# Two-layer block for eight batches: a second-layer loop with the next batch's scores beside the shifted scores, and the router's logits on the first expert product

## The chip, the cores and the metric
One core of a Trainium2 chip. The metric is the device time of one execution in microseconds; lower is better. Engines are called TensorE (PE, its weight loads PEld), VectorE (DVE), ScalarE (ACT), GpSimd (POOL) and SyncE (SP, which here only issues DMAs).

## What is computed
A residual stream x of 8 batches x 128 rows x 256 passes two layers, each a cross-attention and a feed-forward:

```python
x = x + jnp.tanh(g_xattn[0]) * _L0_xattn_ref(_layernorm(x, axis=-1), ctx_1024, L0_xattn_Wq, L0_xattn_Wk, L0_xattn_Wv, L0_xattn_Wo, L0_xattn_gq, L0_xattn_gk)
x = x + jnp.tanh(g_ffn[0]) * _L0_ffn_ref(_layernorm(x, axis=-1), L0_ffn_W_up, L0_ffn_W_gate, L0_ffn_W_down)
x = x + jnp.tanh(g_xattn[1]) * _L1_xattn_ref(_layernorm(x, axis=-1), ctx_1024, fside_BxSx2_0, fside_BxSx2_0, L1_xattn_Wq, L1_xattn_Wkv, L1_xattn_Wout, L1_xattn_bout)
x = x + jnp.tanh(g_ffn[1]) * _L1_ffn_ref(_layernorm(x, axis=-1), L1_ffn_gate_w, L1_ffn_w_gate, L1_ffn_w_up, L1_ffn_w_down)
```

Layer 0 has 16 heads of 128 and a ternary feed-forward of 1024. Layer 1, which the change is about, has 32 heads of 8 with a rotary position term and a softmax over 128 context rows, and then 8 experts of width 176. A softmax over `x @ gate_w.T` picks two experts for each row; all eight are computed and weighted, the others with zero:

```python
logits = x @ gate_w.T
...
top_w, sel = jax.lax.top_k(probs, TOP_K)
...
h = jax.nn.silu(g) * u
out = jnp.einsum('tef,efd->td', h * w_te[:, :, None], w_down)
```

## The kernel before
Everything stays on the chip; a batch of 128 rows is one tile of 128 partitions. Each engine has its own instruction list, written by hand, and waits on semaphores (`wait_ge`) for the others. An engine runs its list in order, so what stands behind a waiting instruction waits too. A float32 product is three matmuls (high by high, low, low by high; `three`, lines 1542 to 1544), so each operand is split: ScalarE copies the high half, VectorE subtracts to get the low half.

The three parts of the program are `layer0_step` for eight batches, `between_layers` (end of layer 0 for batches 6 and 7, start of layer 1 for batch 0), and `layer1_step` for i = 1 to 8. What one batch needs in layer 1:

- normed rows turned (`c_turn`), queries, keys and values (`c_project`, saved by ScalarE in `c_save`, three copies), the rotation (`rope`, two operations on 256 and two on 512 elements a partition), high and low parts stacked (`c_stack`, `stack_los`) into SQ and SK, both turned (`t1`) into QT1 and KT1;
- the scores in 8 groups of 4 heads (`score_group`), only to find each row's maximum (`max_group`, line 1199); the maximum is split in three parts (`split_max`), written into SQ and turned once more (`t2`, saved in QT2);
- the shifted scores, transposed, with the maximum already subtracted, in 8 groups (`shifted_group`), exponentials on ScalarE (`exp_group`, line 721), values and row sums in 8 groups (`av_group`), turned back (`back_turn`), divided (`attn_norm`, into On), turned (`ot2_turn`), multiplied by Wout (`attn_out`), added (`residual`, with the statistics of the norm; GpSimd takes the reciprocal root), normed (`d_norm`), turned (`d_turn`, saved by `d_inputs`);
- the router: `logits`, 8 columns, then `winners` and `first_weight` on VectorE with an exponential on ScalarE (`route`) and `weights` on GpSimd, which end in the tile w_te;
- the experts in 4 chunks of two: `expert_gate`, `expert_up` (6 matmuls of 352 columns each), tanh on ScalarE (`tanh_chunk`), `hidden` on VectorE (gate activation, then times w_te and up), `hidden_turn`, split by `ht_hi2` and `ht_lo2`, and `down`; `d_out` adds.

In turn i the loop has three batches under way: the experts of batch i - 1, the shifted scores, values and output of batch i, and queries, keys, `t1`, scores, maximum and `t2` of batch i + 1. The eight accumulator banks are shared. Scores and shifted scores take turns in the same two banks, sa and sb, so the scores of batch i + 1 stand at the end of the turn, after `attn_norm(i)` has read both; a group may be written when the group two before it has been read. `m1` serves turns, queries and logits, `m2` keys and values and the turned stacks. The last entries of a turn are `d_turn(i)`, two score groups, `down(i - 1, 3)`, `logits(i)` and `t2(i + 1)`.

## Time and profile before

| | |
|---|---|
| time, median of 3 runs | 641.84 us (640.85 to 645.65) |
| the profiled execution: its time | 640.07 us |
| its span | 638.2 us |
| mean granted clock | 0.949 of 2.4 GHz |
| TensorE busy | 558.7 us, 88% of the span |
| VectorE busy | 464.0 us, 73% |
| ScalarE busy | 293.3 us, 46% |
| GpSimd busy | 170.3 us, 27% |

The profile is of one execution. Layer 0 takes the first 336 us, `between_layers` runs to about 392, the loop of layer 1 from there to the end. Busy shares are means over parts with different limits. In a timeline, the number ahead of the engine is the duration, the one ahead of that the start, and a bracket gives the idle time before and what ended it. A granted clock of 1.00 is 2.4 GHz, of 0.50 it is 1.2 GHz.

### The profile page before, as it was taken

The numbers are of one execution on the slowest core, as the hardware profiler recorded it, in microseconds if no ns is written. First come the engines' busy times: TensorE is split into PE (matmuls) and PEld (weight loads), VectorE is DVE, ScalarE is ACT, GpSimd is POOL, SyncE is SP. The second block draws the span as 40 slices with busy tenths as digits, with TensorE's granted clock in tenths as the row PEclk, the third lists the DMA queues.
The fourth block names the chain that finished last, engine by engine and source line by source line (L and its number), as shares of the span: only waits on it lengthen the run. The fifth ranks groups of instructions, "written<-read, shape, count | busy, mean of one in ns | idle before, by whom it ended". The sixth has DMA issues, their size and how long they took to land.

```text
span 638.2 us, 11912 instructions
## 1 busy us (share of the span) xinstructions
PE 558.7 (88%) x4254; PEld 466.6 (73%) x4254; DVE 464.0 (73%) x988; ACT 293.3 (46%) x558; POOL 170.3 (27%) x303
## 2 busy tenths in 40 slices
PE   3678798999999999999888667899898989899987
PEld 2567687888888888888767445687777777777786
DVE  3798978778788787887988657784848584848454
ACT  4675444445454554545645352516252625343322
POOL 3674423344334343442442002011010101010000
PEclk9899889999999999999999895989899998989799
DMA  8900100000000000001413000000000000000000
GB/s 291 342 2 11 57 1 2 1 1 1 2 0 0 0 0 0 0 0 51 137 47 91 1 1 2 1 9 2 10 1 9 3 9 2 1 10 2 9 9 9
DMA packets 17053, 17.92 MB, mean 28 GB/s; under 512 B 2800, under 2 KB 14192, under 8 KB 17008
## 3 DMA queue, kind: packets, MB, share of 16 engines
q1 hardware_dynamic: 16576, 16.73, 8.4%
q8 instruction: 28, 0.46, 0.3%
q10 hardware_dynamic: 432, 0.59, 0.3%
q14 instruction: 17, 0.14, 0.1%
HBM read 16.27 MB, written 1.05 MB: 27 GB/s over the span
## 4 chain that ended last, share of the span: by engine, by line
PE 50%; DVE 29%; issue 10%; POOL 6%; ACT 4%; DMA 1%; DVEq 0%; SPq 0%; POOLq 0%; ACTq 0%
PE bank L1542 9%; PE bank L1548 9%; PE bank L1543 8%; PE bank L1544 8%; DVE Mx L1199 4%; POOL rs L460 3%; PE bank L1642 3%; PE bank L1814 3%; PE bank L1797 2%; PE bank L1673 2%; PE bank L1609 2%; DVE Ks L1059 2%; DVE ss L1027 1%; PE bank L1620 1%; DVE rsum L1071 1%
## 5 line engine op out<-in xcount | busy, mean ns | idle before, releaser
L460 POOL TENSOR_TENSOR rs<-rs,neg_half 128x4 f32<-128x4 f32 x64 | 65.5, 1023 | 5.0
L427 POOL TENSOR_TENSOR var<-mv,eps 128x1 f32<-128x1 f32 x32 | 6.3, 195 | 203.6 <-DVE mv L1252 192.5
L1542 PE MATMUL bank<-W1h,xfT 128*128 128x352 f32 (+1 forms) x144 | 55.1, 382 | 2.1 <-DVE QKT L1291 1.1
L721 ACT ACTIVATE V<-bank 128x512 f32<-128x512 f32 x64 | 38.4, 602 | 36.7 <-PE bank L1797 36.0
L470 POOL TENSOR_TENSOR Pr<-Pr,rinv 128x512 f32<-128x512 f32 x32 | 34.2, 1070 | 64.7 <-DVE rinv L1074 64.7
L1543 PE MATMUL bank<-W1l,xfT 128*128 128x352 f32 (+1 forms) x144 | 49.9, 347 | 0.0
L1544 PE MATMUL bank<-W1h,xfT 128*128 128x352 f32 (+1 forms) x144 | 49.6, 345 | 0.0
L1199 DVE TENSOR_REDUCE Mx<-bank 128x4 f32<-128x512 f32 x64 | 42.3, 683 | 8.4 <-PE bank L1782 8.4
L636 ACT ACTIVATE Pr<-Pr 128x512 f32<-128x512 f32 x32 | 20.2, 632 | 60.4 <-DVE Pr L1049 60.4
L458 POOL TENSOR_TENSOR rs<-ss,p_eps 128x4 f32<-128x4 f32 x64 | 12.8, 200 | 114.5 <-DVE ss L1027 114.5
L1542 PE MATMUL bank<-Woh,OTh 128*128 128x256 f32 x128 | 38.6, 301 | 2.3 <-DVE OTl L1065 2.3
L1291 DVE SCALAR_TENSOR_TENSOR QKT<-QKT,bank 128x352 f32<-128x352 f32 x32 | 16.5, 517 | 31.9 <-ACT QKT L750 31.7
L1542 PE MATMUL bank<-W1h,xaT 128*128 128x512 f32 (+1 forms) x80 | 34.4, 430 | 5.9 <-DVE W1l L923 3.6
L1642 PE MATMUL bank<-T,xfT 128*128 128x512 f32 x128 | 37.2, 416 | 2.1 <-DVE H L1099 1.5
L1609 PEld LDWEIGHTS bank<-QKT 128*128 128x128 f32 x256 | 33.3, 191 | 6.2 <-issue 3.6
L1609 PE MATMUL bank<-QKT 128*128 128x128 f32 x256 | 33.8, 275 | 2.8 <-DVE H L1106 2.8
L1543 PE MATMUL bank<-Wol,OTh 128*128 128x256 f32 x128 | 35.8, 280 | 0.0
L1542 PEld LDWEIGHTS bank<-W1h,xfT 128*128 128x128 f32 x144 | 31.3, 218 | 6.1 <-DVE Wol L1135 1.1
L1544 PE MATMUL bank<-Woh,OTl 128*128 128x256 f32 x128 | 35.7, 279 | 0.0
L1620 PE MATMUL bank<-PT,V 128*128 128x128 f32 x256 | 33.8, 275 | 0.9 <-DVE PT L1118 0.9
L608 ACT ACTIVATE Qs<-bank 128x512 f32<-128x512 f32 x32 | 19.1, 598 | 30.8 <-PE bank L1544 30.8
L1620 PEld LDWEIGHTS bank<-PT,V 128*128 128x128 f32 x256 | 31.6, 191 | 1.7 <-DVE PT L1118 1.1
(211 smaller groups left out, 1682.2 us busy)
## 6 DMA issues: line engine op xcount, KB each, us to landing
W1raw<-in_Wq SPq DMA_DIRECT2D x9, 256.0 KB, 6.0
Woraw<-in_Wo SPq DMA_DIRECT2D x4, 512.0 KB
W1raw<-in_e_gate SPq DMA_DIRECT2D x8, 176.0 KB, 2.5
W1raw<-in_e_up SPq DMA_DIRECT2D x8, 176.0 KB, 3.1
stage<-in_WuT SPq DMA_DIRECT2D x1, 1024.0 KB
stage<-in_WgT SPq DMA_DIRECT2D x1, 1024.0 KB
stage<-in_WdT SPq DMA_DIRECT2D x1, 1024.0 KB
out_x<-X SPq DMA_DIRECT2D x8, 128.0 KB, 1.7
```

The costliest lines, as they stand in the source:

```text
L460: e.tensor_tensor(rs[:, cols], rs[:, cols], neg_half[:, cols], ALU.pow).then_inc(rs_done, 1)
L470: e.tensor_tensor(Pr[:, :, :], Pr[:, :, :], rinv[:, :].unsqueeze(2).to_broadcast([P, HG, P]), ALU.mult).then_inc(norm_done, 1)
L636: e.activation(Pr[:, :, :], Pr[:, :, :], ACT.Exp, scale=float(P) ** 0.5).then_inc(exp_done, 1)
L721: e.activation(E2[:, j % 4, :], s_banks[j % 2][:, :], ACT.Exp, scale=float(D1) ** -0.5)\
L1199: e.tensor_reduce(Mx[:, a:a + HG * (HG - 1) + 1:HG], max_banks(b)[j % 2][:, :] .rearrange("p (h k) -> p h k", h=HG), AX.X, ALU.max).then_i ...
L1542: e.matmul(out, lh, rh, start=start, stop=False)
L1543: e.matmul(out, lh, rl, start=False, stop=False)
L1544: return e.matmul(out, ll, rh, start=False, stop=stop)
L1548: ins = e.transpose(out_bank[:, k * P:(k + 1) * P], src(k), ident[:, :])
L1609: ins = e.matmul(s_bank[:, cols], QT[:, h % 2, cols], KTr[:, h % 2, cols], start=True, stop=True)
L1620: ins = e.matmul(o_bank[:, cols], V[:, h, cols], PT[:, cols], start=True, stop=True)
L1642: ins = e.matmul(out[:, :], xfT[:, part, kt * P:(kt + 1) * P], w, start=(kt == 0 and part == 0), stop=(kt == KT - 1 and part == 1))
```

## The change
The loop of layer 1 gets one stage more. Turn i now holds the experts of batch i - 1, shifted scores, values and output of batch i, scores, maximum and `t2` of batch i + 1, and norm, queries, keys and `t1` of batch i + 2 (its statistics even of i + 3). So `between_layers` also does scores and maximum of batch 1 and queries, keys and `t1` of batch 2. For this:

- shifted scores use only bank sa and wait for the exponentials of the group before; scores of batches 1 to 7 use only bank sb and wait for the maximum of the group before. Group k of the scores takes heads `k ^ 2`, so that it lies in another strip of 32 rows than the shifted group beside it;
- `back_turn` goes to m2 and sa, and `attn_norm` is done half by half; SQ, KT1 and Vn have a second copy, On a tile of its own;
- `logits` is gone: the 8 columns of the router's weights lie behind the first gate chunk, and `winners` reads them from the gate bank once ScalarE's tanh has read it (`g_tanh`); the second gate product waits for that;
- `hidden` is cut in `gate_act` and the rest;
- the lists of each engine are written anew, group by group in the order in which a reader would tell the turn.

The core of the diff (of the lists of `layer1_step` only lines of the new side stand here, in this order ScalarE's start, VectorE's start and end, TensorE's whole; the hunk behind `score_group` is `shifted_group`):

```diff
-        def max_banks(b):
-
-            return (m1, m2) if is_step(b, 0) else s_banks
+        def score_place(b, k):
+
+            if b == 0:
+                return k, s_banks[k % 2]
+            return k ^ 2, sb_bank
 
...
             def exp_group(b, j):
                 e.wait_ge(st_done, SG * b + j + 1)
                 wait_ge(e, av_done, SG * b + j - 3)
-                e.activation(E2[:, j % 4, :], s_banks[j % 2][:, :], ACT.Exp, scale=float(D1) ** -0.5)\
+                e.activation(E2[:, j % 4, :], sa_bank[:, :], ACT.Exp, scale=float(D1) ** -0.5)\
                  .then_inc(e_done, 1)
...
+            def layer1_step(i, cur, nxt, frt, far):
                 if cur:
                     exp_group(i, 0)
+                if frt:
+                    c_inputs(i + 2)
                 if cur:
                     exp_group(i, 1)
+                if frt:
+                    c_save(i + 2)
+                tanh_chunk(i - 1, 0)
+                if cur:
                     exp_group(i, 2)
                     exp_group(i, 3)
+                route(i - 1)
+                tanh_chunk(i - 1, 1)
+                if cur:
                     exp_group(i, 4)
...
             def winners(b):
 
                 n = 7 * b
-                e.wait_ge(route_done, b + 1)
-                e.tensor_copy(lg[:, :], m1[:, D:D + EX]).then_inc(route_step, 1)
+                e.wait_ge(g_tanh, 4 * b + 1)
...
-            def hidden(b, c):
+            def gate_act(b, c):
                 cols = slice(c * 2 * CH, (c + 1) * 2 * CH)
                 n = 4 * b + c
                 e.wait_ge(g_tanh, n + 1)
                 e.scalar_tensor_tensor(out=H2[:, cols], in0=H2[:, cols], scalar=1.0, in1=g_bank[:, 0:2 * CH],
                                        op0=ALU.add, op1=ALU.mult).then_inc(g_act, 1)
+
+            def hidden(b, c):
+                n = 4 * b + c
                 e.wait_ge(g_act, n + 1)
...
+            def layer1_step(i, cur, nxt, frt, far):
+                if nxt:
+                    max_group(i + 1, 0)
+                if frt:
+                    c_inputs(i + 2)
+                if nxt:
+                    max_group(i + 1, 1)
+                winners(i - 1)
+                gate_act(i - 1, 0)
+                if nxt:
+                    max_group(i + 1, 2)
                 split_lo(i, 1, 3)
+                if frt:
+                    rope(i + 2)
+                first_weight(i - 1)
+                if nxt:
+                    max_group(i + 1, 3)
+                gate_act(i - 1, 1)
+                hidden(i - 1, 0)
                 split_lo(i, 1, 4)
+                if frt:
+                    rope_sum(i + 2)
+                if nxt:
+                    max_group(i + 1, 4)
+                hidden(i - 1, 1)
+                if nxt:
...
+                ht_lo2(i - 1, 2)
+                if nxt:
+                    t2_save(i + 1)
                 if cur:
                     attn_out(i)
+                if far:
+                    c_norm(i + 3)
+                    ctx_lo(i + 3)
                 if cur:
                     residual(i)
+                ht_lo2(i - 1, 3)
                 if cur:
                     d_norm(i)
                     d_inputs(i)
...
             def c_turn(b):
 
                 e.wait_ge(c_xn, b + 1)
-                wait_ge(e, route_step, 7 * (b - 2) + 1)
                 if is_step(b, 0):
                     e.wait_ge(kt_saved, SLOTS - 1)
                     e.wait_ge(ft_lo, B - 1)
+                elif b <= 2:
+                    e.wait_ge(t1q_saved, b)
+                else:
+                    e.wait_ge(d_xlo, b - 2)
                 turn(turned_bank(b), lambda k: xn[:, 0, k * P:(k + 1) * P], KT, c_turned)
 
...
+            def score_group(b, k):
+
+                j, scored = score_place(b, k)
+                if k == 0:
                     e.wait_ge(t1q_saved, b + 1)
                     e.wait_ge(t1k_saved, b + 1)
+                if b > 0:
...
                     e.wait_ge(t2_saved, b + 1)
-                elif j >= 2:
-                    e.wait_ge(e_done, SG * b + j - 1)
-                if is_step(b, 0) and j < 2:
-                    e.wait_ge((o_lo, pt_saved)[j], SLOTS)
+                    wait_ge(e, on_done, 2 * b)
+                wait_ge(e, e_done, SG * b + j)
...
             def back_turn(b, half):
 
                 e.wait_ge(ov_saved, 2 * b + half + 1)
-                e.wait_ge(e_done, SG * b + SG - 1 + half)
-                turn(s_banks[half], lambda k: OvT[half][:, k * P:(k + 1) * P], HG, back_done)
-
-            def ot2_turn(b, t1_of):
+                if half == 0:
+                    e.wait_ge(vn_saved, min(b + 2, B - 1) + 1)
+                    e.wait_ge(qk_saved, min(b + 2, B - 1) + 1)
+                else:
+                    e.wait_ge(e_done, SG * b + SG)
+                turn((m2, sa_bank)[half], lambda k: OvT[half][:, k * P:(k + 1) * P], HG, back_done)
...
-            def logits(b):
-                e.wait_ge(d_xlo, b + 1)
-                for kt in range(KT):
-                    wh, wl = w2("route", kt, EX)
-                    ins = three(m1[:, D:D + EX], xfT[:, 0, kt * P:(kt + 1) * P], xfT[:, 1, kt * P:(kt + 1) * P],
-                                wh, wl, kt == 0, kt == KT - 1)
...
             def expert_half(b, c, m, out, done, used):
 
                 wait_ge(e, used, 4 * b + c)
                 for kt in range(KT):
-                    wh, wl = w2("exp", 4 * c + 2 * m + kt, 2 * CH)
-                    ins = three(out[:, 0:2 * CH], xfT[:, 0, kt * P:(kt + 1) * P], xfT[:, 1, kt * P:(kt + 1) * P],
-                                wh, wl, kt == 0, kt == KT - 1)
+                    n = 4 * c + 2 * m + kt
+                    a, z = exp_place(n), exp_place(n) + exp_width(n)
+                    ins = three(out[:, 0:z - a], xfT[:, 0, kt * P:(kt + 1) * P], xfT[:, 1, kt * P:(kt + 1) * P],
+                                w1h[:, a:z], w1l[:, a:z], kt == 0, kt == KT - 1)
                 ins.then_inc(done, 1)
 
...
+            def expert_gate(b, c):
+
+                experts_ready(b, c)
+                if c == 0:
+                    wait_ge(e, dres_done, b)
+                if c == 1:
+                    e.wait_ge(route_step, 7 * b + 1)
                 expert_half(b, c, 0, g_bank, g2_done, g_act)
 
             def expert_up(b, c):
...
+            def layer1_step(i, cur, nxt, frt, far):
                 if cur:
                     shifted_group(i, 0)
+                if nxt:
+                    score_group(i + 1, 0)
+                if frt:
+                    c_turn(i + 2)
+                expert_gate(i - 1, 0)
+                if cur:
+                    av_group(i, 0)
                     shifted_group(i, 1)
+                if nxt:
+                    score_group(i + 1, 1)
+                if frt:
+                    c_project(i + 2)
+                if cur:
+                    av_group(i, 1)
                     shifted_group(i, 2)
+                if nxt:
+                    score_group(i + 1, 2)
+                expert_up(i - 1, 0)
+                if cur:
+                    av_group(i, 2)
                     shifted_group(i, 3)
                 if nxt:
+                    score_group(i + 1, 3)
+                expert_gate(i - 1, 1)
+                if cur:
+                    av_group(i, 3)
                     shifted_group(i, 4)
+                if nxt:
+                    score_group(i + 1, 4)
+                expert_up(i - 1, 1)
+                if cur:
                     shifted_group(i, 5)
+                if nxt:
+                    score_group(i + 1, 5)
+                hidden_turn(i - 1, 0)
+                expert_gate(i - 1, 2)
                 if cur:
                     av_group(i, 4)
                     shifted_group(i, 6)
                 if nxt:
+                    score_group(i + 1, 6)
                 if cur:
                     av_group(i, 5)
+                expert_up(i - 1, 2)
+                if cur:
+                    back_turn(i, 0)
                     shifted_group(i, 7)
+                if nxt:
+                    score_group(i + 1, 7)
+                hidden_turn(i - 1, 1)
                 if cur:
                     av_group(i, 6)
+                expert_gate(i - 1, 3)
+                if cur:
                     av_group(i, 7)
+                expert_up(i - 1, 3)
+                if frt:
+                    t1(i + 2)
+                hidden_turn(i - 1, 2)
                 if cur:
                     back_turn(i, 1)
+                down(i - 1, 0)
+                if nxt:
+                    t2(i + 1)
+                down(i - 1, 1)
+                if cur:
+                    ot2_turn(i)
+                hidden_turn(i - 1, 3)
+                down(i - 1, 2)
                 if cur:
                     attn_out(i)
+                down(i - 1, 3)
                 if cur:
                     d_turn(i)
```

How it moves instructions. First TensorE at the end of a full turn, from the last matmul of `attn_out` (W1h, W1l are Wout's halves and the output rows) on. Before:

```order
L1544 MATMUL bank<-W1h,W1l 128x256
L1548 MATMUL bank<-ident,QKT 128x128 x3
L1782 MATMUL bank<-stage 128x128 x4
L1542 MATMUL bank<-Woh,T 128x256
L1543 MATMUL bank<-Wol,T 128x256
L1544 MATMUL bank<-Woh,T 128x256
```

After, with `down(i - 1, 3)` (Woh, Wol and T), `d_turn(i)` (xn) and the first shifted group of the next turn:

```order
L1583 MATMUL bank<-W1h,W1l 128x256
L1581 MATMUL bank<-Woh,T 128x256
L1582 MATMUL bank<-Wol,T 128x256
L1583 MATMUL bank<-Woh,T 128x256
L1581 MATMUL bank<-Woh,T 128x256
L1582 MATMUL bank<-Wol,T 128x256
L1583 MATMUL bank<-Woh,T 128x256
L1581 MATMUL bank<-Woh,T 128x256
L1582 MATMUL bank<-Wol,T 128x256
L1583 MATMUL bank<-Woh,T 128x256
L1587 MATMUL bank<-ident,xn 128x128 x2
L1851 MATMUL bank<-stage,QKT 128x128 x4
```

A turn of hidden rows, a score group and `down(i - 1, 2)` stood behind `attn_out`; now `down(i - 1, 3)` follows it directly.

VectorE around the same place, from the low half of the output rows (`attn_out`) on; line 1244 is `residual`, 1249 and 1252 its statistics, 1306 `ht_lo2`, 1257 `d_norm`. Before:

```order
L1238 TENSOR_TENSOR W1l<-bank,W1h 128x256
L1199 TENSOR_REDUCE Mx<-bank 128x4
L1306 TENSOR_TENSOR T<-bank,T 128x384
L1199 TENSOR_REDUCE Mx<-bank 128x4
L1244 SCALAR_TENSOR_TENSOR X<-bank,tgates,X 128x256
L1249 BN_STATS stats<-X 128x6
L1252 BN_AGGR mv<-stats 128x2
L1306 TENSOR_TENSOR T<-bank,T 128x384
L1199 TENSOR_REDUCE Mx<-bank 128x4 x2
L1257 TENSOR_SCALAR xn<-X,mv,rstd 128x256
```

After (1268 is `residual`, 1273 and 1276 the statistics, 1333 `ht_lo2(i - 1, 3)`, 1281 `d_norm`; 1167 and 1173 are `c_norm` and `ctx_lo` of batch i + 3):

```order
L1262 TENSOR_TENSOR W1l<-bank,W1h 128x256
L1167 TENSOR_SCALAR xn<-X,mv,rstd 128x256
L1173 TENSOR_TENSOR cT<-ctxT_sb,cT 128x128
L1268 SCALAR_TENSOR_TENSOR X<-bank,tgates,X 128x256
L1273 BN_STATS stats<-X 128x6
L1276 BN_AGGR mv<-stats 128x2
L1333 TENSOR_TENSOR T<-bank,T 128x384
L1281 TENSOR_SCALAR xn<-X,mv,rstd 128x256
```

The maxima are gone from between, and `ht_lo2(3)` stands behind the statistics as `ht_lo2(2)` or `(3)` did before.

VectorE at the router. Before, at the end of a turn, behind all maxima: `split_max`, `winners`, `t2_save`, `first_weight`:

```order
L1205 TENSOR_SCALAR stage<-Mx 128x32
L1207 SCALAR_TENSOR_TENSOR Mr<-Mx,stage 128x32
L1210 CAST stage<-Mr 128x32
L1212 TENSOR_TENSOR stage<-Mr,stage 128x32
L1269 COPY lg<-bank 128x8
L1272 MAX top<-lg 128x8
L1275 MAX_INDEX topi<-top,lg 128x8
L1277 CAST topf<-topi 128x2
L1278 TENSOR_TENSOR gap<-top 128x1
L1217 COPY stage<-bank 128x1024
L1283 TENSOR_SCALAR rw<-rw 128x1
L1285 RECIPROCAL rw<-rw 128x1
```

After, from the second maximum of a turn on: `winners`, `gate_act(0)` (line 1315), the third maximum, the first half of `rope`, `first_weight`:

```order
L1222 TENSOR_REDUCE Mx<-bank 128x4
L1293 COPY lg<-bank 128x8
L1296 MAX top<-lg 128x8
L1299 MAX_INDEX topi<-top,lg 128x8
L1301 CAST topf<-topi 128x2
L1302 TENSOR_TENSOR gap<-top 128x1
L1315 SCALAR_TENSOR_TENSOR QKT<-QKT,bank 128x352
L1222 TENSOR_REDUCE Mx<-bank 128x4
L1189 TENSOR_TENSOR stage<-stage,sin 128x256
L1191 TENSOR_TENSOR stage<-stage,sin 128x256
L1307 TENSOR_SCALAR rw<-rw 128x1
L1309 RECIPROCAL rw<-rw 128x1
```

The router moved in between the maxima of the next batch.

## Rows read from the trace of the kernel before

**Rows 1.** The page, part 5, the maxima (line 1199): busy us, mean ns, idle before.
```profile
L1199 DVE TENSOR_REDUCE Mx<-bank 128x4 f32<-128x512 f32 x64 | 42.3, 683 | 8.4 <-PE bank L1782 8.4
```
**Rows 2.** Windows cut at each `d_turn`; engines' busy us, then PEclk, DMA share, GB/s.
```profile
336.00:388.06 52.06, 36.80 (x345) 27.89 (x343) 35.96 (x73) 24.74 (x42) 5.62 (x23) 0.92 0.10 28
388.06:423.64 35.58, 30.91 (x270) 24.12 (x271) 27.64 (x64) 13.66 (x31) 4.74 (x10) 0.87 0.01 2
...
490.28:521.57 31.29, 28.57 (x279) 22.63 (x279) 21.92 (x61) 13.55 (x31) 3.41 (x10) 1.00 0.02 6
...
554.80:588.41 33.61, 31.03 (x280) 24.66 (x280) 22.09 (x61) 13.55 (x31) 3.41 (x10) 0.90 0.02 6
588.41:618.33 29.92, 27.63 (x229) 22.71 (x229) 14.63 (x43) 9.78 (x21) 2.02 (x7) 0.83 0.02 5
618.33:638.20 19.87, 16.25 (x109) 14.98 (x109) 9.42 (x27) 4.19 (x10) 1.27 (x5) 1.00 0.04 14
```
**Rows 3.** Windows around falls of the granted clock, same columns.
```profile
421.20:424.60 3.40, 2.48 (x26) 1.73 (x25) 2.91 (x8) 0.38 (x1) 1.43 (x3) 1.00 0.02 5
...
523.60:530.40 6.80, 6.27 (x35) 5.61 (x35) 4.30 (x18) 1.80 (x5) 1.98 (x7) 0.50 0.07 22
...
359.75:363.15 3.40, 3.07 (x15) 2.58 (x16) 2.39 (x6) 0.57 (x1) 0.00 (x0) 0.50 0.00 0
```
**Rows 4.** Timeline of TensorE in the turn from 521.57, at 2.4 GHz.
```profile
533.80 0.39 PE L1797 MATMUL bank<-stage 32*128 32x128 f16 x4
534.13 0.42 PE L1542 MATMUL bank<-W1h,xfT 128*128 128x352 f32 x1
...
535.29 0.43 PE L1814 MATMUL bank<-V,Qs 128*32 128x128 f32 x8
...
537.20 0.39 PE L1542 MATMUL bank<-W1h,xaT 128*128 128x256 f32 x1
...
548.36 0.41 PE L1782 MATMUL bank<-stage 24*128 24x128 f16 x8
548.70 0.39 PE L1542 MATMUL bank<-Woh,T 128*128 128x256 f32 x1
...
550.28 0.38 PE L1542 MATMUL bank<-W1h 128*128 128x256 f32 x1
...
554.80 0.44 PE L1548 MATMUL bank<-ident,xn 128*128 128x128 f32 x2 [0.52 <-DVE xn L1257]
```
**Rows 5.** Timeline of VectorE at the end of that turn.
```profile
551.39 0.47 DVE L1244 SCALAR_TENSOR_TENSOR X<-bank,tgates,X 128x256 f32<-128x256 f32 x1
...
552.61 0.18 DVE L1252 BATCH_NORM_AGGREGATE mv<-stats 128x2 f32<-128x6 f32 x1
552.71 0.52 DVE L1306 TENSOR_TENSOR T<-bank,T 128x384 fp32r<-128x384 f32 x1
...
555.70 0.42 DVE L1262 TENSOR_TENSOR xfT<-bank,xfT 128x256 fp32r<-128x256 f32 x1 [0.35 <-ACT xfT L737]
```
**Rows 6.** Timelines of VectorE and GpSimd, router and first weighted hidden product.
```profile
525.30 0.17 DVE L1269 COPY lg<-bank 128x8 f32<-128x8 f32 x1
...
526.30 0.15 DVE L1278 TENSOR_TENSOR gap<-top 128x1 f32<-128x1 f32 x1
...
527.39 0.16 DVE L1285 RECIPROCAL rw<-rw 128x1 f32<-128x1 f32 x1
...
528.85 0.20 POOL L498 TENSOR_TENSOR w_te<-w_one,w_two 128x8 f32<-128x8 f32 x1
...
530.93 0.71 DVE L1299 SCALAR_TENSOR_TENSOR QKT<-QKT,w_te,bank 128x176 f32<-128x176 f32 x2 [0.42 <-PE bank L1544]
```
**Rows 7.** Timeline of ScalarE: the first save of `c_project`, what follows the saves, a tanh.
```profile
538.89 0.38 ACT L691 ACTIVATE stage<-bank 128x256 f32<-128x256 f32 x1 [0.99 <-PE bank L1544]
...
539.70 0.41 ACT L757 ACTIVATE T<-bank 128x256 fp32r<-128x256 f32 x1
...
540.73 0.46 ACT L750 ACTIVATE QKT<-bank 128x352 f32<-128x352 f32 x1
```

476 lines of the change are left out of this document (210 added, 266 removed).

## The prediction

> **What bounds the kernel now.** I read the windows by step first, then the list of what TensorE waited for, then the timelines of one step of the second layer. The windows [rows 2] are cut where TensorE turns the normed rows for the experts (`d_turn`), once a batch, so one window is one turn of `layer1_step`. The first covers `between_layers`: TensorE is busy 36.80 of 52.06 us, so there it waits. In the turns of the loop it is busy nearly always: 28.57 of 31.29 us in the turn that ran wholly at 2.4 GHz, 31.03 of 33.61 in one that did not (three more such turns take 33.2 to 33.4). VectorE is busy 22 us in both. So the loop is bound by TensorE: its work, some 2.7 us of waits, and its clock. The granted clock falls to 1.2 GHz for some 6.8 us in four of the five full turns. Rows 3 show what stands ahead: 3.40 us in which TensorE was busy 2.48, with no single wait over 0.52 us (the bracket of the last of [rows 4]), and then, as in the stretch from 523.60, the lower level. The same turn costs 33.3 us with such a stretch and 31.3 without: 2.0 us, while a rate halved over 6.27 busy us would cost more. Part of it hides waits that were there anyway.
>
> **What the change takes away.** Three parts.
> 1. The router's own six matmuls (`logits`, 8 columns each) go; their columns ride on the first expert product (360 columns instead of 352, nothing to speak of). They stand last in a turn and take 0.65 us, an estimate from six matmuls at a little over 0.1 each.
> 2. Shifted scores of batch i and scores of batch i+1 now stand side by side in other 32-row strips of the array. One group of four takes 0.33 us (533.80 to 534.13), a pair in two strips 0.34 (548.36 to 548.70) [rows 4]. Before, 16 groups fill about 13 slots a turn; now 8. That is 5 x 0.33 = 1.65 us less TensorE work.
> 3. The waits for the maxima at the end of the turn (0.4), for `d_norm` (0.5), for the normed output (0.4) and for the split maxima ahead of `t2` (0.5 to 1.1) lose their places, since the scores of the next batch are done early: the 2.7 us of waits of the clean turn.
> Work that stays: 28.57 - 0.65 - 1.65 = 26.3 us a turn.
>
> **What it adds: waits.** Both score banks are now single: a shifted group waits for the exponentials of the one before, a score group for the maximum of the one before. The exponentials fit between (0.6 us each, with over 1 us of other work between). The maxima do not, because VectorE's queue holds other things ahead of them. I walk one full turn at 2.4 GHz from its first shifted group (time 0), with a product of 1.16 us (534.13 to 535.29), 0.35 for a values group (an estimate, a little over a score group), 0.34 for a pair [rows 4].
> - *Start.* `d_turn` stood 0.35 ahead. Its result is split and ready 1.32 us after its start (555.70 + 0.42 - 554.80) [rows 4, 5], at 0.97. VectorE then does `d_out`, 0.45, which frees the gate bank: the first product starts at 1.4. TensorE was free from 0.34 but for a turn of 0.2: wait 0.85.
> - *Third pair.* The query and context products start at 1.4 + 1.16 + 0.35 + 0.34 = 3.25. ScalarE saves their result from 1.69 us on (537.20 to 538.89) [rows 4, 7], at 4.94; three saves take 0.81, only then the tanh of the first gate, 0.46: 6.2. VectorE's queue has `winners` and the gate's product ahead of the third maximum: router 1.15 (525.30 to 526.45) [rows 6], gate about 0.5, maximum 0.68 [rows 1]: 8.6. The score group needs it; TensorE reaches it at 7.1: wait 1.5.
> - *Second up product.* It needs the bank that `hidden(0)` reads, and `hidden(0)` needs the expert weights. After 8.6 two halves of the rotation (0.8, from 0.68 for 512 elements), two small steps 0.35: 9.7; GpSimd takes from 527.55 to 529.05, 1.5 [rows 6]: 11.2; `hidden(0)` 0.71: 11.9. TensorE reaches it at 10.8: wait 1.1.
> - *Sixth score group.* Behind `hidden(0)` stand the sum of the rotation (1.4, two of 0.68) and the fifth maximum: 14.0, TensorE there at 13.35: 0.65.
> - *Last down product.* TensorE's queue now has `attn_out`, `down(3)`, `d_turn` in a row. `down(3)` needs the low half from `ht_lo2(3)`, and this stands behind `residual` and its statistics on VectorE. `attn_out` started at 550.28, its sum at 551.39, the low half at 552.71 until 553.23 [rows 4, 5]: 2.95 us from start to end, of which `attn_out` fills 0.82: wait 2.1. Before, three groups, a turn of the hidden rows and `down(2)` covered it. `d_norm` is ready by the time `down(3)` ends, so no more is lost there.
> Together 0.85 + 1.5 + 1.1 + 0.65 + 2.1 = 6.2; a clean turn takes 26.3 + 6.2 = 32.5, less 0.1 for signals that arrive together: 32.4 (before 31.3). Each wait is from rows of one execution; I allow 1.5 us a turn either way.
>
> **The clock.** The wait of 2.1 us with 0.85 us close behind leaves TensorE idler than in any stretch ahead of a fall in rows 3. So I expect the lower level once in every turn. Its price: nothing if it hides in waits, 2.0 as measured, 2.8 if none of a 6.8 us stretch is hidden (6.27 busy us at 0.55 of the speed). After the wait comes dense work (`down(3)`, then the first product), and a dense stretch got the clock back after 3.4 us (359.75 to 363.15, busy 3.07) [rows 3]; I take 1.5. The Trainium skill, "TensorE: Matmul & The Clock Gate", section on HAM oscillation, ties the fall to idle gaps longer than any that this turn would have, by which the price would be nothing. This trace speaks against that: the clock fell with no wait over 0.52 us.
>
> **The sum**, against the profiled execution (span 638.2, its time 640.07, 1.77 below the median of the three runs, 641.84):
> - Four full turns (i = 2 to 5): 32.4 + 1.5 = 33.9 each, 135.6 against 131.2: +4.4.
> - Turn 1, with four weight splits of 1.4 to 1.7 us on VectorE; two now stand in the chain of the router and the maxima, +3.0: 36.9 against 35.58 [rows 2]: +1.3.
> - Turn 6 has no query product, no rotation: the third pair no longer waits for the saves: 28.9 + 1.5 = 30.4 against 33.61: -3.2.
> - Turn 7, values alone: 27.1 + 1.5 = 28.6 against 29.92: -1.3.
> - Tail (19.87 before [rows 2]): the router waits for a whole product and its tanh instead of `logits`: +1.0.
> - `between_layers` takes on the query product, turns, rotation and stacking of batch 2: 2.0 us of TensorE and 4.5 of VectorE net, into 52.06 us of which TensorE is busy 36.80 [rows 2]. The end, where scores(1) stood alone behind the turns, gets shorter by about 5; ahead of it the feed-forward of batch 7 is held by `rope(1)`, which stands ahead of `ffn_norm` on VectorE, by 4, and the loop of shifted groups by 3: +2, with bounds -4 and +8.
> Sum +4.2: 644.3 us. SQ's second copy, the banks in new places, 16 more columns in a weight split and two 4 KB loads instead of one of 8 KB cost nothing here: no row waits for them.
>
> **Rivals.** (1) *The clock keeps its upper level*: seven stretches at 1.5 less, 633.8. For it: the turn of 31.29 us kept it with a wait of 1.1 [rows 2]. Against: rows 3. (2) *VectorE keeps up*: if `w_te` is ready before TensorE has done the fifth pair (10.8 us into the turn, against my 11.2), and the third maximum with it, the middle waits of 3.25 us vanish in five turns: 16 us less, 628. It decides if `winners` starts a microsecond and a half earlier than I have it. For it: VectorE is idle a third of the turn [rows 2]. Against: its queue is strict in order, and `tanh` stands behind the saves. (3) *Slower: a second low stretch.* The waits of 1.5 and 1.1 lie within 5 us of each other in the middle of the turn; if they bring the clock down again, each full turn pays 2.0 more (the measured price), 10 us: 654. It decides if the third pair waits over about 1.5 us. For it: ahead of the fall at 424.6 no wait was that long [rows 3]; against: there small matmuls stood between the waits, here whole products do.
>
> **How the numbers follow.** Forecast 0.44 (own range 638 to 650), rival 1 0.13, rival 2 0.14, rival 3 0.29. One per cent of 641.84, about what a measurement can tell from no change, puts the bounds at 635.4 and 648.3. The forecast's case gives 0.03 faster, 0.30 same, 0.11 slower; rival 1 gives 0.09 and 0.04; rival 2 0.14 faster; rival 3 0.04 same, 0.25 slower. Together 0.26, 0.38, 0.36. The range reaches into rivals 2 and 3: 630 to 660.
>
> **What would show it.** In the changed profile: turns by `d_turn` of about 33.9 us; one wait of 2.1 us of TensorE for T (the low half) in each of seven turns; waits for Mx and for the hidden product in the middle; VectorE's queue idle ahead of lg for ScalarE's tanh; PEclk near 0.95 a turn. Turns under 32 us would make the forecast wrong through rival 1 or 2 (the clock tells which), turns over 35.5 through rival 3; a first `d_turn` more than 5 us off 390 would say that `between_layers` was mis-sized.

## Result and the profile after

The changed kernel takes 670.2 us (median of 4 runs, 669.7 to 675.4) against 641.35 in the same session: ratio 1.045, 95% interval 1.038 to 1.052. Slower by 4.5%, where 644.3 was forecast and 660 was the upper end. Its profiled execution has a span of 667.7 us against 638.2: 29.5 us to account for.

The windows cut at each `d_turn` as in [rows 2], of the changed kernel (engines' busy us, then PEclk, DMA share, GB/s):

```profile
336.00:403.20 67.20, 45.37 (x391) 33.74 (x389) 45.52 (x96) 28.50 (x51) 9.03 (x30) 0.82 0.07 22
403.20:442.62 39.42, 32.75 (x274) 25.45 (x274) 27.76 (x63) 13.70 (x31) 4.68 (x10) 0.82 0.00 1
442.62:477.00 34.38, 29.56 (x268) 22.83 (x268) 21.97 (x59) 13.76 (x31) 3.51 (x10) 0.86 0.02 5
477.00:511.55 34.55, 29.90 (x282) 23.49 (x281) 22.90 (x61) 13.81 (x31) 3.53 (x11) 0.90 0.01 5
511.55:544.00 32.45, 27.80 (x276) 21.99 (x275) 22.38 (x60) 13.76 (x31) 3.52 (x10) 0.95 0.02 6
544.00:580.27 36.27, 31.51 (x276) 24.72 (x275) 21.63 (x56) 13.67 (x30) 2.03 (x7) 0.81 0.01 5
580.27:611.95 31.68, 26.99 (x248) 21.04 (x247) 17.70 (x48) 10.28 (x23) 2.03 (x7) 0.84 0.02 5
611.95:643.00 31.05, 26.06 (x209) 20.22 (x208) 11.49 (x35) 9.87 (x21) 2.03 (x7) 0.84 0.01 5
643.00:667.70 24.70, 18.30 (x95) 16.54 (x93) 9.07 (x27) 4.21 (x10) 1.27 (x5) 0.78 0.04 12
```

Against [rows 2] the first window is longer by 15.1 us, turn 1 by 3.8, turns 2 to 5 together by 6.5 (137.65 against 131.16), turn 6 shorter by 1.9, turn 7 longer by 1.1, the tail by 4.8. Half of the loss lies ahead of the first turn. And the clock column is lower in seven of the nine windows: 1.00 nowhere, 0.78 to 0.86 in most.

Between the layers TensorE stands still again and again. Its timeline there (start, us, engine, line, operation, [idle before, and what ended it]):

```profile
357.20 0.69 PE L1587 MATMUL bank<-ident,xn 128*128 128x128 f32 x2 [4.78 <-DVE xn L976]
...
359.54 3.78 PE L1681 MATMUL bank<-T,xfT 128*128 128x512 f32 x8 [1.10 <-DVE xfT L1144]
...
368.46 0.61 PE L1819 MATMUL bank<-ident,stage 128*128 128x128 f16 x8 [1.78 <-ACT QKT L730]
...
371.86 0.44 PE L1587 MATMUL bank<-ident,xn 128*128 128x128 f32 x2 [1.82 <-DVE xn L1167]
...
375.19 1.09 PE L1587 MATMUL bank<-ident,H 128*128 128x128 f32 x4 [2.12 <-DVE H L1123]
...
388.14 0.60 PE L1838 MATMUL bank<-QKT,stage 24*128 24x128 f16 x4 [1.80 <-DVE Mx L1222]
...
403.20 0.44 PE L1587 MATMUL bank<-ident,xn 128*128 128x128 f32 x2 [2.83 <-DVE xn L1281]
```

Of the six long waits the first is for `ffn_norm` of batch 7, which stands behind `rope(1)` and `rope_sum(1)` on VectorE. After it the eight products for up and gate take 3.78 us, at 1.2 GHz. The next are for ScalarE's save of batch 1's turned keys (behind a tanh), for `c_norm(2)`, and for the gated hidden rows, whose product stands behind `ctx_lo(2)`. In all four, work of batches 1 and 2 is what TensorE waits for, or it stands ahead of what batch 7 needs. The last two are for a maximum of batch 1 and for `d_norm(0)`.

In the turns, the list of what TensorE waited for, from 404 to 640 (us in total, times, longest):

```profile
PE bank L1581 <- DVE T L1333: 12.0, 6, 2.3
PE bank L1581 <- DVE QKT L1326: 8.0, 7, 1.5
PE bank L1838 <- DVE Mx L1222: 6.8, 8, 1.0
PE bank L1587 <- DVE xfT L1286: 3.0, 5, 0.7
```

These are the waits that the prediction had walked: last down product, second up product, third score group, start. Around them the clock falls, here at the end of the turn from 511.55 and in the middle of the next (windows, same columns as above):

```profile
539.20:542.60 3.40, 1.67 (x15) 1.46 (x13) 2.32 (x7) 0.42 (x1) 0.93 (x2) 1.00 0.02 5
542.60:546.00 3.40, 2.71 (x22) 2.24 (x23) 1.75 (x5) 0.98 (x2) 0.55 (x1) 0.75 0.00 0
546.00:549.40 3.40, 3.40 (x25) 2.42 (x25) 0.96 (x3) 0.74 (x2) 0.00 (x0) 0.50 0.11 39
...
552.80:556.20 3.40, 2.43 (x25) 1.66 (x24) 2.89 (x13) 1.30 (x4) 0.08 (x1) 1.00 0.00 0
556.20:559.60 3.40, 2.35 (x24) 1.76 (x23) 2.74 (x6) 1.55 (x3) 1.19 (x5) 0.76 0.00 0
559.60:563.00 3.40, 3.40 (x19) 2.82 (x18) 2.71 (x7) 1.75 (x3) 0.00 (x0) 0.50 0.02 5
```

That makes two low stretches in the turn from 544.00, where the forecast had one. The length at the lower level of any window is 2 x (1 - PEclk) x its length (PEclk is 1 or 0.5 at any time); added over the windows from 336 on, that is 53 us before and 103 after. Below this sum is called the *low time*.

VectorE at the end of the turn from 511.55, the counterpart of [rows 5]:

```profile
540.91 0.48 DVE L1268 SCALAR_TENSOR_TENSOR X<-bank,tgates,X 128x256 f32<-128x256 f32 x1 [0.74 <-PE bank L1583]
...
542.14 0.18 DVE L1276 BATCH_NORM_AGGREGATE mv<-stats 128x2 f32<-128x6 f32 x1
542.24 0.53 DVE L1333 TENSOR_TENSOR T<-bank,T 128x384 fp32r<-128x384 f32 x1
543.25 0.42 DVE L1281 TENSOR_SCALAR xn<-X,mv,rstd 128x256 f32<-128x256 f32 x1 [0.49 <-POOL rstd L441]
```

The residual starts when `attn_out` ends on TensorE; everything up to `d_norm` at 543.25 hangs on it in one chain, and `ht_lo2(3)` (L1333) only sits in its gap. And the start of the router, the counterpart of [rows 6, 7], with the third maximum behind it:

```profile
518.17 0.17 DVE L1293 COPY lg<-bank 128x8 f32<-128x8 f32 x1 [2.17 <-ACT QKT L765]
...
519.22 0.52 DVE L1315 SCALAR_TENSOR_TENSOR QKT<-QKT,bank 128x352 f32<-128x352 f32 x1
519.65 0.69 DVE L1222 TENSOR_REDUCE Mx<-bank 128x4 f32<-128x512 f32 x1
```

The maxima still take 0.69 us each [rows 1].

### The profile page after: what moved, and what is told of

It is laid out like the page before. It is cut to its first block, busy times and chain, and to the rows that moved or that the text cites. A ratio compares the mean times of both kernels' runs of the same rounds, so it can differ in the third digit from the quotient of the medians.

```text
span 667.7 us, 11870 instructions
## 1 busy us (share of the span) xinstructions
PE 561.4 (84%) x4206; PEld 463.6 (69%) x4206; DVE 466.4 (70%) x988; ACT 295.1 (44%) x558; POOL 171.4 (26%) x304
## 4 chain that ended last, share of the span: by engine, by line
PE 57%; DVE 23%; issue 8%; POOL 6%; ACT 4%; DMA 1%; DVEq 0%; SPq 0%; POOLq 0%; ACTq 0%
PE bank L1581 12%; PE bank L1587 11%; PE bank L1583 9%; PE bank L1582 9%; POOL rs L472 3%; PE bank L1868 3%; PE bank L1681 3%; PE bank L1716 2%; PE bank L1851 2%; PE bank L1648 2%; DVE Ks L1076 2%; DVE Mx L1222 2%; DVE ss L1044 1%; PE bank L1659 1%; DVE rsum L1088 1%
## 5 line engine op out<-in xcount | busy, mean ns | idle before, releaser
L1222 DVE TENSOR_REDUCE Mx<-bank 128x4 f32<-128x512 f32 x64 | 43.7, 686 | 21.1 <-PE bank L1838 20.8
L482 POOL TENSOR_TENSOR Pr<-Pr,rinv 128x512 f32<-128x512 f32 x32 | 34.3, 1071 | 64.8 <-DVE rinv L1091 64.8
L1581 PEld LDWEIGHTS bank<-W1h,xfT 128*128 128x128 f32 x128 | 29.9, 234 | 22.9 <-DVE QKT L1326 9.6
L1581 PE MATMUL bank<-Woh,T 128*128 128x256 f32 x88 | 27.5, 313 | 14.0 <-DVE T L1333 13.9
L1581 PE MATMUL bank<-W1h,xaT 128*128 128x512 f32 (+1 forms) x80 | 35.3, 441 | 3.9 <-DVE W1l L940 3.6
L1648 PE MATMUL bank<-QKT 128*128 128x128 f32 x256 | 33.8, 275 | 2.9 <-DVE H L1123 2.9
L1659 PE MATMUL bank<-PT,V 128*128 128x128 f32 x256 | 33.9, 275 | 0.9 <-DVE PT L1135 0.9
L1659 PEld LDWEIGHTS bank<-PT,V 128*128 128x128 f32 x256 | 31.6, 191 | 1.7 <-DVE PT L1135 1.1
L622 ACT ACTIVATE Qs<-bank 128x512 f32<-128x512 f32 x32 | 19.1, 598 | 30.8 <-PE bank L1583 30.8
```

The source lines that it names most:

```text
L482: e.tensor_tensor(Pr[:, :, :], Pr[:, :, :], rinv[:, :].unsqueeze(2).to_broadcast([P, HG, P]), ALU.mult).then_inc(norm_done, 1)
L1222: e.tensor_reduce(Mx[:, a:a + HG * (HG - 1) + 1:HG], scored[:, :] .rearrange("p (h k) -> p h k", h=HG), AX.X, ALU.max).then_inc(smax_done, 1)
L1581: e.matmul(out, lh, rh, start=start, stop=False)
L1648: ins = e.matmul(s_bank[:, cols], QT[:, h % 2, cols], KTr[:, h % 2, cols], start=True, stop=True)
L1659: ins = e.matmul(o_bank[:, cols], V[:, h, cols], PT[:, cols], start=True, stop=True)
```

## Experiments

All change the kernel after, but for one that changes the kernel before. "Idle products" are matmuls of 128x256 with weights that are already there, into a PSUM bank that nobody uses at that place; their results are thrown away, and the outputs are the same. The windows of the table are cut at VectorE's `d_inputs`, about one us behind each `d_turn` (so 336 to the first, turn 1, the mean of turns 2 to 5, 6, 7, and the tail), of each kernel's profiled execution, whose low time stands last.

| kernel | median us | to first | 1 | 2-5 | 6 | 7 | tail | low time |
|---|---|---|---|---|---|---|---|---|
| before | 641.35 | 53.2 | 35.3 | 32.8 | 33.8 | 29.7 | 19.0 | 53 |
| after | 670.2 | 68.1 | 39.6 | 34.3 | 31.7 | 31.0 | 23.9 | 103 |
| e1_lo3_first | 667.4 | 68.5 | 38.6 | 33.8 | 31.5 | 30.8 | 23.0 | 95 |
| e2_ffn_first | 675.9 | 66.2 | 39.5 | 34.3 | 31.7 | 31.0 | 22.9 | 99 |
| e3_fill | 667.7 | 70.0 | 38.9 | 33.9 | 32.1 | 27.8 | 23.0 | 69 |
| e4_tanh_first | 673.7 | 67.8 | 38.0 | 34.3 | 35.1 | 33.7 | 22.5 | 127 |
| e5_between | 661.9 | 59.4 | 39.0 | 34.5 | 31.7 | 31.0 | 24.0 | 100 |
| e6_fill_between | 667.5 | 61.9 | 37.4 | 34.4 | 35.2 | 34.3 | 23.8 | 99 |
| e7_cover | 659.9 | 68.9 | 40.5 | 33.9 | 27.1 | 26.7 | 23.4 | 78 |
| e8_fill_two | 653.0 | 67.3 | 39.0 | 31.8 | 28.4 | 29.3 | 21.5 | 41 |
| e9_fill_end | 660.7 | 69.9 | 39.0 | 32.8 | 28.4 | 29.9 | 23.0 | 78 |
| e10_fill_up | 672.6 | 69.5 | 39.6 | 34.5 | 31.6 | 33.2 | 22.4 | 105 |
| e11_cover_two | 648.4 | 68.8 | 37.9 | 31.6 | 29.2 | 26.8 | 21.5 | 61 |
| e12_all | 633.7 | 60.7 | 36.3 | 31.2 | 27.1 | 26.8 | 21.5 | 30 |
| b1_before_fill | 647.3 | 55.4 | 34.8 | 33.6 | 34.0 | 26.6 | 19.0 | 58 |
| e13_moves | 637.6 | 57.7 | 38.2 | 30.8 | 29.9 | 28.7 | 21.5 | 51 |
| e14_all_tanh | 624.1 | 57.7 | 33.4 | 29.7 | 30.5 | 31.6 | 21.4 | 32 |

One kernel's executions differ too, and their granted clock with them: of five of e2_ffn_first, one ran with a span of 664.5 at a mean clock of 0.915, four with 673.7 to 674.0 at 0.894. So a difference of under 6 us between two medians is read from the windows, not from the median. The profiled execution need not lie at the median: that of e2_ffn_first took 666.5 us (median 675.9), of b1_before_fill 642.1 (647.3), of e14_all_tanh 631.3 (624.1). And a window has its own spread: ahead of the first turn nine of the kernels (after, e1, e3, e4, e7 to e11) are the same program and took 67.3 to 70.0 us; e12_all and e14_all_tanh, alike there, took 60.7 and 57.7. So a single window of that stretch is good to about 3 us.

**e1_lo3_first.** The last low half ahead of the residual:

```diff
+                ht_lo2(i - 1, 3)
                 if cur:
                     residual(i)
-                ht_lo2(i - 1, 3)
-                if cur:
                     d_norm(i)
```

> The changed kernel with one move on VectorE: the last low half of a turn (ht_lo2 of chunk 3) ahead of the attention residual and its statistics. Theory A (the wait is a cost by itself): TensorE's wait ahead of the last down product, 13.9 us in 7 turns, goes down to under 1 us each and the time falls by 8 to 14 us, to 656-662. Theory B (the wait only moves: the residual and its statistics come later by the same two operations and d_turn waits instead): 667-672, no difference. Theory C (the gap is what lets the clock fall): besides the waits, low-clock stretches go, and the time falls by more than the waits do, to under 656.

667.4 us, ratio to before 1.042 (1.033 to 1.051). The wait only moved, from the last down product to `d_turn` (waits of TensorE from 404 to 640):

```profile
PE bank L1586 <- DVE xn L1281: 12.5, 7, 2.1
PE bank L1580 <- DVE QKT L1326: 7.6, 7, 1.5
```

This is theory B: the place of `ht_lo2` is not the cause. One turn of this kernel ran at the upper level throughout, and gives the bare price of the new turn: 31.51 us with TensorE busy 26.73.

```profile
511.66:543.17 31.51, 26.73 (x273) 21.00 (x273) 22.33 (x61) 13.64 (x32) 3.51 (x10) 1.00 0.02 6
```

**e2_ffn_first.** Between the layers on VectorE, `rope(1)` and `rope_sum(1)` from ahead of `max_group(0, 2)` to behind `ffn_norm(i - 1)`.

> The changed kernel with one move on VectorE between the layers: maxima 2 and 3 and the feed-forward norm of batch 7 ahead of rope(1) and rope_sum(1). Theory A (TensorE's wait of 4.78 us ahead of turn_ffn_in(7), and the low clock that follows it from 358 to 363, are the price of the deeper pipeline's place between the layers): the wait falls to about 1.5 us, the first d_turn comes 4 to 7 us earlier than 403.2, the time is 663-667. Theory B (the stretch is bound by VectorE's whole work there, which does not change): the first d_turn stays within 2 us of 403.2 and the time is 669-672.

The profiled execution has the wait at 2.65 instead of 4.78 us, but `ffn_in_lo` then stood behind the rotation and the next wait grew from 1.10 to 1.81; the first window is 1.9 us shorter than in the changed kernel, which is within its spread of 3 us. That is theory B by its number: one move alone hands the wait on. The median, 675.9 (ratio 1.053, 1.046 to 1.061), is that of the lower clock above, and outside the range of either theory.

**e4_tanh_first.** On ScalarE `tanh_chunk(i - 1, 0)` ahead of `c_save(i + 2)`.

> The changed kernel with one move on ScalarE in a turn: the first tanh ahead of c_save of batch i+2 (three copies of which the first waits for the projection). Theory A (VectorE's wait for the first tanh, 19.6 us in 8 turns, holds back the third maximum and the first up product): the waits of the third score group (6.8 us in 8) fall to nearly nothing and the time falls by 4 to 10 us, to 660-666. Theory B (the rope, which comes behind c_save, then comes later and takes the place of the wait; VectorE's work sets the middle of the turn): 668-672.

673.7 us (1.051, 1.043 to 1.058). The waits for the maxima fell from 6.8 us to 2.2, and yet turns 2 to 5 took the same 34.3 us, at a clock of 0.85 in each: TensorE was busy 30.3 us of them where it is busy 26.7 at the upper level. That looks like theory B, though the time is a little above its range, but e14_all_tanh showed otherwise.

**e3_fill, e8_fill_two, e9_fill_end, e10_fill_up.** Idle products in the waits of a turn: 7, 8 and 16 (ahead of the third score group, of `expert_up(0)`, of `down(3)`); 10 and 14 (ahead of `expert_up(1)`, of `down(3)`); the 14 alone; the 10 alone. The form of all:

```diff
+                fill(m3, 10)
                 expert_up(i - 1, 1)
...
                     attn_out(i)
+                    fill(u_bank, 14)
                 down(i - 1, 3)
```

> The changed kernel with idle products of 128x256 (results thrown away, in a PSUM bank that is free there) put on TensorE into each turn's waits: 7 ahead of the third score group, 8 ahead of the first up product, 16 ahead of the last down product. They add no wait for anything and take 0.12 us each at the high clock, 3.7 us a turn, which is what TensorE now waits at these three places (0.9, 1.2 and 2.0 us). Theory C (the short waits are what lets the clock fall to half for about 7 us once or twice in a turn): the granted clock is 1.00 in nearly all of 410-640 and the time falls by 2 a stretch, 10 to 20 us, to 650-660, although no wait is shorter. Theory A (the waits are the cost and the clock falls for another reason): the clock stays at 0.81 to 0.95 in the turns, and the time is 670-680.

> The changed kernel with idle products in a turn only where the waits are surely as long: 10 ahead of the second up product and 14 ahead of the last down product, 2.9 us a turn against 3.5 us of waits there. Theory C (short waits let the clock fall, low clock costs 0.3 to 0.4 us for each us of it): low clock in 404-644, 68 us now, falls to under 30 us and the time by 8 to 15 us, to 655-662. If the waits alone were the cost: 669-673.

> The changed kernel with 14 idle products of 128x256 ahead of the last down product of each turn and none elsewhere (e8_fill_two had these and 10 ahead of the second up product, and its turns 2 to 5 ran at 1.00 in 31.7 us). Theory E (the long wait at the end of the turn is the one that lets the clock fall): turns 2 to 5 run at 0.95 or more in 31.5 to 32.5 us, the time is 652-658. Theory M (the two waits in the middle, 1 us each, are enough by themselves): one low stretch a turn is left, 33 to 34 us a turn, 660-665.

> The counterpart: 10 idle products ahead of the second up product of each turn and none at its end. Theory E: the end still lets the clock fall once a turn, turns 2 to 5 at 0.90 or less in 33 to 34 us, 660-666. Theory M: the clock stays up in turns 2 to 5, 31.5 to 32.5 us, 652-658.

e3_fill (667.7, 1.041, 1.031 to 1.051) came between the ranges of its two theories. It cut the low time but put 3.7 us of work in each turn, half of it ahead of the wrong up product: with TensorE busy 32 of 34 us the gain was used up. Its text calls the wait for `hidden(0)` that of the first up product; it is the second's, which e8_fill_two mends. That kernel takes 653.0 us (1.021, 1.013 to 1.030): 17 us faster than the changed kernel, by adding work. Four of its turns, of which one stands here, ran wholly at the upper level, in 31.7 to 32.0 us, with 2.9 us of idle products each:

```profile
442.33:474.03 31.70, 29.48 (x297) 23.81 (x297) 22.27 (x60) 13.62 (x32) 3.50 (x10) 1.00 0.02 6
```

This is theory C. The halves: the products at the end alone (e9_fill_end) gave 660.7 (1.028, 1.021 to 1.036), turns 2 to 5 in 31.7, 32.5, 33.2 and 33.9 us, with a low time of 78 us; those in the middle alone (e10_fill_up) gave 672.6 (1.047, 1.040 to 1.055), a low time of 105 us, nothing. Neither theory fits both runs: 660.7 lies in theory M's range (660 to 665) and not in theory E's (652 to 658), and 672.6 lies above both. Of the 62 us of low time that both fills take away together, the end alone takes 25 and the middle alone none. So the clock falls at either place, and filling the middle pays only once the end is filled.

**e7_cover, e11_cover_two.** The attention output earlier, so that more products cover the residual's chain:

```diff
-                down(i - 1, 1)
                 if cur:
                     ot2_turn(i)
-                hidden_turn(i - 1, 3)
-                down(i - 1, 2)
+                down(i - 1, 1)
                 if cur:
                     attn_out(i)
+                hidden_turn(i - 1, 3)
+                down(i - 1, 2)
                 down(i - 1, 3)
```

> The changed kernel with the attention output earlier in a turn: on TensorE ot2_turn ahead of the second down product, and attn_out ahead of the last hidden turn and the third down product, so that the residual's chain (VectorE, GpSimd, VectorE, 3.1 us from the last product of attn_out to d_turn) has 2.4 us of products beside it instead of 1.1; on ScalarE its copy ahead of move_v. Theory A' (the end of the turn is bound by this chain with its cover gone, not by the place of ht_lo2): the wait ahead of the last down product and ahead of d_turn, 12.0 us in 6 turns now, falls by 1.0 to 1.5 a turn to under 6 us, and with it some low-clock stretches: 652-663. Theory B (VectorE sets the turn): the wait turns up at the first maximum or at hidden, 667-672.

> The earlier attention output again (ot2_turn ahead of the second down product, attn_out ahead of the last hidden turn and the third down product), now with the copies behind it in the old order on ScalarE and ctx_lo of batch i+3 behind ht_lo2 on VectorE; in e7_cover ctx_lo had waited 2.19 us for ScalarE ahead of the residual. Theory A' (the chain from attn_out to d_turn is the end of the turn): the wait ahead of the last down product falls from 2.0 to under 0.7 us a turn, the turns by 1.5 us or more, 648-658. Theory B (VectorE sets the turn): 658-665, the wait turns up elsewhere.

Each of the two also moved ScalarE's `ot2_save(i)` ahead of `move_v` and `c_ctx`. In e7_cover (659.9, 1.030, 1.021 to 1.040) the end's wait was still 10.7 us in 7: the edit had put ScalarE's copy of the context behind its wait for the last hidden turn, and VectorE stood with it ahead of the residual (its timeline):

```profile
541.93 0.29 DVE L1173 TENSOR_TENSOR cT<-ctxT_sb,cT 128x128 fp32r<-128x128 f32 x1 [2.19 <-ACT cT L696]
```

e11_cover_two puts ScalarE's copy of the context back and VectorE's `ctx_lo(i + 3)` behind `ht_lo2(i - 1, 3)`. It takes 648.4 us (1.007, 1.003 to 1.012), the end's wait is 4.2 us in 7, and two turns ran at the upper level in 30.40 us, 1.1 less than in e1_lo3_first. This is theory A': what sets the end of the turn is the chain from `attn_out` to `d_turn` with too little beside it. The moves on the three queues together give 22 us. By an estimate from the 1.1 us, some 8 of it is the bare length of seven turns; the rest came with the low time, which fell from 103 to 61 us.

**e5_between, e6_fill_between.** Between the layers, once the order of VectorE and ScalarE (six moves, named in the expectation), once 104 idle products in the waits and no move.

```diff
                 ffn_in_hi(i - 1)
+                c_stack(1)
                 tanh_up(i - 1, 0)
-                c_stack(1)
                 split_hi(i, B, 4)
+                t1k_save(1)
                 tanh_up(i - 1, 1)
-                t1k_save(1)
-                hidden_hi(i - 1, 0)
                 c_ctx(2)
+                hidden_hi(i - 1, 0)
```

> The changed kernel with six moves between the layers and none in the turns: the feed-forward norm of batch 7 ahead of rope(1); ScalarE's c_stack(1) ahead of tanh_up(7,0), t1k_save(1) ahead of tanh_up(7,1), c_ctx(2) ahead of hidden_hi(7,0); VectorE's lnc_stats(2) and c_norm(2) earlier and times_gate(7,1) ahead of ctx_lo(2). Theory A (TensorE's waits of 4.78, 1.78, 1.82 and 2.12 us there come from the order in which the two engines serve batches 1 and 2, not from their work): the four waits fall to under 4 us together, and the first inputs of the experts, at 404.1 now, come at 396 to 399. Theory B (TensorE's own work there is longer by what was brought forward from the first turn, and sets it): 402 or later. The time of all by A 661-666, by B 668-671; it swings by some 5 us with the number of low-clock stretches in either.

> The changed kernel with 104 idle products of 128x256 put into TensorE's waits between the layers (34 ahead of turn_ffn_in(7), 12 ahead of t2(0), 12 ahead of c_turn(2), 14 ahead of turn_hidden(7,1), 12 ahead of the sixth score group of batch 1, 20 ahead of the first d_turn), 12.5 us at the high clock in 15.1 us of waits; nothing else waits less. Theory C (the clock falls after waits, and low clock makes a good part of the 14.9 us by which this stretch is longer than before): the low clock in 336-404, 24.5 us now, falls to under 8 us, and the first inputs of the experts come 4 to 8 us earlier, at 396 to 400. Theory A (the waits alone): the low clock may go, but 404 stays within 2 us, since the waits set the pace.

The first window of each, e5_between's:

```profile
336.00:395.37 59.37, 44.78 (x401) 33.59 (x399) 45.42 (x96) 28.96 (x52) 8.82 (x30) 0.83 0.09 25
```

and e6_fill_between's, with its sixth turn:

```profile
336.00:397.89 61.89, 51.76 (x491) 41.97 (x490) 44.02 (x94) 28.61 (x53) 9.01 (x30) 0.97 0.07 24
572.96:608.13 35.17, 31.14 (x244) 23.85 (x242) 17.76 (x48) 10.38 (x23) 2.03 (x7) 0.69 0.02 5
```

The order alone takes 8.7 of 68.1 us away at nearly the same low time (20 us there, 24.5 in the changed kernel); the clock alone takes 6.2 away with every move left as it was. They overlap: with the new order this window took 57.7 us in e13_moves without idle products (clock 0.82), and 60.7 and 57.7 in e12_all and e14_all_tanh with them (0.86 and 0.94). e5_between kept its gain to the end: 661.9 (1.033, 1.026 to 1.040). e6_fill_between did not: 667.5 (1.041, 1.031 to 1.051), because turns 6 and 7 fell to clocks of 0.69 and 0.70, longer by 3.5 and 3.3 us. When the low stretches come in a turn hangs on what went before it: the program of these turns is the changed kernel's.

**e12_all, e13_moves, e14_all_tanh, b1_before_fill.** All that helped together; the same without idle products; the first with e4's move; and the kernel before with 8 idle products ahead of each `t2`.

> The changed kernel with all that has helped: the moves between the layers of e5_between, the earlier attention output of e11_cover_two, idle products between the layers (18, 8, 12 and 20), 10 ahead of each second up product and 8 and 6 in the last turn. If between the layers (8 us by order, 3 by clock), the turns (2 us of clock and 1.5 of wait each in 6) and the tail (3 of clock) add up: 670 - 11 - 21 - 3 = 635, range 628-642, beside 641 to 643 of the kernel before. If the gains overlap or later stretches give them back as in e6_fill_between: 645-655.

> e12_all without its idle products: the moves between the layers (e5_between, 8 us) and the earlier attention output (e11_cover_two, 22 us) alone. If the two add up: 670 - 8 - 22 = 640, range 636-644. If the phase of the low clock gives part back: 644-650. The idle products are then worth the difference to 633.7.

> e12_all with ScalarE's first tanh ahead of c_save, as in e4_tanh_first. Theory A (the third score group's wait, 8.1 us in 9, is a cost at high clock, and e4 showed nothing because the clock was lower there by 23 us of low stretches): 627-631. Theory B (VectorE sets the middle of the turn, the wait moves to hidden): 632-636.

> The kernel before with 8 idle products of 128x256 ahead of the transposes t2 of each turn, where TensorE waits 0.5 to 1.1 us (5.2 us in 7). Theory C (short waits let the clock fall in the kernel before too, about 2.0 us a turn in six turns): its turns run at 1.00 in 31.3 to 31.8 us each and the time falls to 630-636, so that the new order has no lead over the old at equal clock. Theory D (in the kernel before the fall comes from another place than this wait): 640-645.

e12_all takes 633.7 us, ratio 0.983 (0.975 to 0.991): faster than both kernels, though by less than 2% against the one before. e13_moves takes 637.6 (0.994, 0.991 to 0.997): the order gives 32 us of the 36, the idle products 4 (628.7 to 635.3 us with them, 636.0 to 640.6 without). e14_all_tanh takes 624.1 (0.970, 0.961 to 0.979), below even the range of its theory A. Its turns 2 to 5, at the upper level, are 0.8 us shorter than e12_all's that ran so (30.4): the wait that was worth nothing in e4_tanh_first is worth that once the clock stays up. Turn 1, one of turns 2 to 5, and turn 6:

```profile
393.67:427.03 33.36, 28.79 (x283) 22.50 (x283) 27.46 (x64) 13.80 (x32) 4.82 (x10) 1.00 0.00 1
427.03:456.64 29.61, 28.00 (x283) 22.25 (x283) 22.41 (x60) 13.68 (x32) 3.65 (x10) 1.00 0.02 6
545.77:576.26 30.49, 28.22 (x252) 22.24 (x252) 17.64 (x48) 10.32 (x24) 2.02 (x7) 0.83 0.02 6
```

b1_before_fill missed: 647.3 (1.004, 1.000 to 1.009), above the ranges of both theories, and by its turns theory D. The wait ahead of `t2` shrank from 5.2 us to 0.9, and three of its four turns 2 to 5 still had their low stretch:

```profile
461.20:492.52 31.32, 29.68 (x289) 23.60 (x287) 21.93 (x61) 13.55 (x31) 3.40 (x10) 1.00 0.02 5
492.52:526.60 34.08, 32.49 (x289) 26.32 (x287) 22.09 (x61) 13.55 (x31) 3.41 (x10) 0.90 0.02 5
```

TensorE is busy 32.49 of 34.08 us in the second and its clock fell all the same. The products stood too late: here are the 3.40 us ahead of its fall and the low stretch itself, and the idle products with `t2` behind them:

```profile
490.20:493.60 3.40, 2.52 (x25) 1.92 (x23) 3.05 (x7) 0.38 (x1) 1.00 (x2) 0.99 0.00 0
493.60:500.40 6.80, 6.80 (x40) 6.12 (x38) 4.03 (x17) 0.41 (x3) 1.22 (x5) 0.51 0.07 22
495.02 2.05 PE L2031 MATMUL bank<-W1h 128*128 128x256 f32 x8
```

The clock fell at 493.6, while the idle products began at 495.02 and, at the lower level, took 2.05 us where the wait had been 0.5 to 1.1. In the three low turns of 2 to 5 they began 1.4 to 4.3 us behind the fall. What stands ahead of the fall is `d_turn` with the waits for the maxima and for `d_norm`, 0.38 and 0.52 us, as in [rows 3], and no run filled those. At equal clock the old turn takes 31.3 and the new one, in e1_lo3_first, 31.5.

## Why the prediction was wrong

The forecast sum was +4.2 us, measured were +29.5. Of the 25 us that the parts missed together, 13.1 lie in `between_layers`, 3.8 in the tail, 2.5 in turn 1, 2.1 in turns 2 to 5, 1.3 and 2.4 in turns 6 and 7.

**Right: what the change takes away.** 26.3 us of TensorE work a turn was forecast; at the upper level it is 26.73 (e1_lo3_first) and 26.80 (e11_cover_two).

**Right in place, a little too long: the waits.** In the turn from 511.55 they are 0.69 at the start (0.85 forecast), 0.96 at the third score group (1.5), 1.04 at the second up product (1.1), 1.95 at the last down product (2.1); that at the sixth score group (0.65) is not there. 4.6 us against 6.2. The third maximum ended 8.5 us behind the first shifted group (8.6 forecast), the weights 10.9 (11.2). A clean turn takes 31.5, not 32.4. For the last wait, the price was right and the cause half so: the prediction laid it on the place of `ht_lo2(3)`, and e1_lo3_first showed that with this moved `d_turn` waits the same 2 us. The cover that was taken from the residual's chain is the cause (e11_cover_two). The prediction had named this cover and yet priced the wait by `ht_lo2` alone.

**Wrong: the price of the clock.** The sum took 1.5 us a turn. The prediction's own rows gave 2.0 us for a low stretch of 6.8 us, 0.29 for each; the discount rested on the clock coming back sooner, and the sign that it gave, PEclk near 0.95 a turn, stands for a low time of only 3.4 us. Turns 2 to 5 had 33.5 us of low time together, 8.4 each. They took 34.4 on average, 2.9 above the clean one, 0.35 for each us of low time. That the sum per turn, 33.9, came out near is luck: the clean turn was 0.9 too long and the clock 1.4 too cheap. Three of the five full turns (the first, second and fifth, clocks 0.82, 0.86 and 0.81) had two stretches: rival 3, in part, at a third wait of 0.96 us where it was to need 1.5. Turns 6 and 7 missed by 1.3 and 2.5 (31.7 against 30.4, 31.05 against 28.6), each with some 10 us of low time; e7_cover, with the earlier attention output, ran both at 1.00 in 27.1 and 26.7.

Over a whole execution the price is the low time times about 0.3: the two spans of e2_ffn_first differ by 9.4 us for 30 us of low time (0.31), 620.4 at 0.989 and 629.3 at 0.967 of e14_all_tanh by 8.9 for 28 (0.32), the shortest and the longest of e11_cover_two (641.4 at 0.960, 649.9 at 0.934) by 8.5 for 34 (0.25). By that the 50 us of low time that the change adds are worth 12 to 16 of its 29.5 us. This is worked out, not measured by itself; e8_fill_two, which took 62 us of low time away, gained 17.

**Wrong, and the largest part: `between_layers`.** +2 was forecast, bounds -4 and +8; it came to +15.1. The note that a first `d_turn` more than 5 us off 390 would say so holds: 403.2. Four terms were too small. The feed-forward of batch 7 was to be held by 4 us; the first shifted group came 9.0 later, because behind `ffn_norm` there are three more waits for the chains of batches 1 and 2 (1.78, 1.82, 2.12), none of which the prediction walked as it walked the turn. The loop of shifted groups was to be longer by 3 and the end shorter by 5; from first shifted group to `d_turn` it took 30.5 against 24.4. VectorE was to have 4.5 us more work there and had 9.6 (45.52 against 35.96). And no clock stood in the term at all, though TensorE idles most there. e5_between measures the order at 8.7 us and e6_fill_between the clock at 6.2, overlapping. With the order mended 57.7 us are left against 53.2 before; this rest was not told apart.

**Too small: turn 1 and the tail.** Turn 1 was to be 36.9 and took 39.4, with two low stretches; e14_all_tanh ran it at 1.00 in 33.4. The tail was to be 1.0 longer and was 4.8: at a clock of 1.00 (e11_cover_two, 21.5) it is 2.5 longer. Most of that is the router behind the first product: TensorE waits 1.27 us ahead of the second gate product and 1.72 ahead of the second up product there, where it waited 0.27 and 0.60 before. The rest goes with the clock.

**What lets the clock fall.** The changed turn has no wait over 2.3 us, and its clock fell once or twice; filled with products it stayed up (e8_fill_two). The kernel before fell with no wait over 0.52 us in the 3.4 us ahead, and its two waits at `d_turn` were filled in no run, so there the cause is not shown. The Trainium skill, "TensorE: Matmul & The Clock Gate", section "A second HAM failure mode: psum-queue depth-cycling", tells of a kernel where short idle times between groups of matmuls, coming often, made the clock swing between its two levels. The trace of the changed kernel agrees with that. The prediction weighed only the section on oscillation, by long gaps, against the trace.

## What to carry to other kernels

A deeper pipeline is paid for where it is filled: walk the part between the loops, queue by queue, with the same care as one turn of the loop, since that is where an instruction for a later batch stands ahead of one that is late now. When small matmuls are merged, ask what they covered: here the score groups were the cover of a chain over three engines, and the earlier attention output, with the copies in its way moved too, gave back 22 of 29 us. Once several waits of one to two us stand in a turn, count the clock as a cost of its own, and try edits at a steady clock: idle products in a wait as long as they are tell in one run what the clock costs (but look first where it falls: behind that place they did nothing in b1_before_fill), and a move that shows nothing at a low clock may be worth 0.8 us a turn at the upper one.

## What the hardware showed that was not expected

- More work made the kernel faster: 2.9 us of idle products a turn took 17 us off (670.2 to 653.0), low time 103 to 41 us.
- The executions of one unchanged kernel spread by 1.4% with the mean granted clock (e2_ffn_first 664.5 at 0.915 and 674.0 at 0.894, e14_all_tanh 620.4 at 0.989 and 629.3 at 0.967).
- A low stretch costs less than the 0.5 us for each us that its half rate would give: 0.25 to 0.35 here. That part of TensorE's slower work goes into waits that are there anyway is the likely reason, and was not measured by itself.
- Where low stretches fall depends on what ran before: e6_fill_between, with every turn as in the changed kernel, lost in turns 6 and 7 (clocks 0.69 and 0.70, against 0.84) what it had won ahead of turn 1.
